# Mixture of experts on one core: token chunks of 512 columns, three units ahead, low parts in a ring of three

### What does this kernel compute?

```python
def _L1_ffn_ref(x, Wg, W1, W2, W3, b3):
    logits = jnp.einsum('bsd,de->bse', x, Wg)
    top_logits, top_idx = jax.lax.top_k(logits, TOP_K)
    top_w = jax.nn.softmax(top_logits, axis=-1)
    onehot = jax.nn.one_hot(top_idx, NUM_EXPERTS, dtype=x.dtype)
    C = jnp.sum(onehot * top_w[..., None], axis=-2)
    h = jnp.einsum('bsd,edf->bsef', x, W1)
    g = jnp.einsum('bsd,edf->bsef', x, W3) + b3
    act = jax.nn.silu(h) * g
    out = jnp.einsum('bse,bsef,efd->bsd', C, act, W2)
    return out
...
    t = t + _L1_ffn_ref(_ln_t(t), L1_ffn_Wg, L1_ffn_W1, L1_ffn_W2, L1_ffn_W3, L1_ffn_b3)
```

### What does the change do?

Chunks of 512 tokens take the place of 384: nine chunks where there were twelve, and 72 passes of an expert for 96. `hidden` runs three units ahead of `down`, and the rings of hidden values and of their high parts (`A_RING`) go from three to four. The ring of low parts stays at three, so that `split` gets a wait of its own, for the `down` that last read its buffer. The fifth chunk spans both images and is stored in two pieces. The gates' own part ahead of the chunks keeps its bands of 384.

```diff
@@ -1601,7 +1601,9 @@
 
 
 UPC = NE * FT
-AHEAD = 2
+AHEAD = 3
+WIDE = 512
+LO_RING = 3
 A_RING = AHEAD + 1
 LO_ROW = 32
 
@@ -1722,19 +1724,21 @@
                     dve.tensor_tensor(lo, t_ps[LO_ROW:GATES, c % 2, 0:BAND], lo.bitcast(F32), ALU.subtract).then_inc(lo_s, 1)
 
 
-        work = [w_f[i][:, :, :].rearrange("p u c -> p (u c)").rearrange("p (k n) -> p k n", n=BAND) for i in range(2)]
+        work = [w_f[i][:, :, :].rearrange("p u c -> p (u c)").rearrange("p (k n) -> p k n", n=WIDE) for i in range(2)]
         silu, a_f = work[0][:, 0:2, :], work[0][:, 2:2 + A_RING, :]
         gates, mix = work[1][:, 0:2, :], work[1][:, 2:4, :]
-        a_hi = sb("e_ahi", [P, A_RING, BAND], F32R, ctx)
-        a_lo = sb("e_alo", [P, A_RING, BAND], F32R, ctx)
+        a_hi = sb("e_ahi", [P, A_RING, WIDE], F32R, ctx)
+        a_lo = sb("e_alo", [P, LO_RING, WIDE], F32R, ctx)
         psum = lambda n: ctx.enter_context(nc.psum_tensor("e_" + n, [P, 2, 512], F32))
         h_ps, g_ps, z_ps, c_ps = psum("h_ps"), psum("g_ps"), psum("z_ps"), psum("c_ps")
         s = {n: sem("e_s_" + n) for n in ("h", "g", "silu", "gated", "hi", "lo", "down", "spread", "gates", "mixed", "added")}
         stored = sem("stored")
         block = ctx.enter_context(nc.Block())
 
+        NC = IMGS * TOK // WIDE
+
         def chunk(n):
-            return slice(n * BAND, (n + 1) * BAND) if isinstance(n, int) else bass.ds(n * BAND, BAND)
+            return slice(n * WIDE, (n + 1) * WIDE) if isinstance(n, int) else bass.ds(n * WIDE, WIDE)
 
         def chunks(eng, step):
             step(0, True)
@@ -1752,7 +1756,7 @@
                     if i or not isinstance(n, int) or n:
                         pe.wait_ge(s_read, UPC * n + i)
                     for k, (ws, xs) in enumerate(((w_hi, x_hi), (w_lo, x_hi), (w_hi, x_lo))):
-                        mm = pe.matmul(dst[:, i % 2, 0:BAND], ws[w][:, i, :], xs[:, chunk(n)], start=(k == 0), stop=(k == 2))
+                        mm = pe.matmul(dst[:, i % 2, 0:WIDE], ws[w][:, i, :], xs[:, chunk(n)], start=(k == 0), stop=(k == 2))
                     mm.then_inc(s_done, 1)
 
             def down(n, i):
@@ -1761,11 +1765,11 @@
                 if f == 0:
                     if e or not isinstance(n, int) or n:
                         pe.wait_ge(s["mixed"], NE * n + e)
-                    pe.matmul(c_ps[:, e % 2, 0:BAND], sel[:, e, :], gate[:, chunk(n)], start=True,
+                    pe.matmul(c_ps[:, e % 2, 0:WIDE], sel[:, e, :], gate[:, chunk(n)], start=True,
                               stop=True).then_inc(s["spread"], 1)
                 pe.wait_ge(s["lo"], UPC * n + i + 1)
                 for k, (ws, a) in enumerate(((w_hi, a_hi), (w_lo, a_hi), (w_hi, a_lo))):
-                    mm = pe.matmul(z_ps[:, e % 2, 0:BAND], ws[2][:, i, :], a[:, i % A_RING, :],
+                    mm = pe.matmul(z_ps[:, e % 2, 0:WIDE], ws[2][:, i, :], a[:, i % (A_RING if a is a_hi else LO_RING), :],
                                    start=(f == 0 and k == 0), stop=(f == FT - 1 and k == 2))
                 mm.then_inc(s["down"], 1)
 
@@ -1790,7 +1794,7 @@
                 act.wait_ge(s["h"], u + 1)
                 if i or not isinstance(n, int) or n:
                     act.wait_ge(s["gated"], u)
-                act.activation(silu[:, i % 2, :], h_ps[:, i % 2, 0:BAND], ACT.Silu).then_inc(s["silu"], 1)
+                act.activation(silu[:, i % 2, :], h_ps[:, i % 2, 0:WIDE], ACT.Silu).then_inc(s["silu"], 1)
 
             def round_unit(n, i):
                 u = UPC * n + i
@@ -1803,7 +1807,7 @@
                 act.wait_ge(s["spread"], NE * n + e + 1)
                 if e or not isinstance(n, int) or n:
                     act.wait_ge(s["mixed"], NE * n + e)
-                act.activation(gates[:, e % 2, :], c_ps[:, e % 2, 0:BAND], ACT.Copy).then_inc(s["gates"], 1)
+                act.activation(gates[:, e % 2, :], c_ps[:, e % 2, 0:WIDE], ACT.Copy).then_inc(s["gates"], 1)
 
             def step(n, more):
                 for i in range(UPC):
@@ -1830,13 +1834,15 @@
                 if not isinstance(n, int) or u >= A_RING:
                     dve.wait_ge(s["lo"], u + 1 - A_RING)
                 dve.wait_ge(s["g"], u + 1)
-                dve.scalar_tensor_tensor(a_f[:, i % A_RING, :], g_ps[:, i % 2, 0:BAND], b3_sb[:, i:i + 1], silu[:, i % 2, :],
+                dve.scalar_tensor_tensor(a_f[:, i % A_RING, :], g_ps[:, i % 2, 0:WIDE], b3_sb[:, i:i + 1], silu[:, i % 2, :],
                                          ALU.add, ALU.mult).then_inc(s["gated"], 1)
 
             def split(n, i):
 
                 dve.wait_ge(s["hi"], UPC * n + i + 1)
-                dve.tensor_tensor(a_lo[:, i % A_RING, :], a_f[:, i % A_RING, :], a_hi[:, i % A_RING, :].bitcast(F32),
+                if i >= LO_RING or not isinstance(n, int) or n:
+                    dve.wait_ge(s["down"], A_RING - LO_RING + UPC * n + i)
+                dve.tensor_tensor(a_lo[:, i % LO_RING, :], a_f[:, i % A_RING, :], a_hi[:, i % A_RING, :].bitcast(F32),
                                   ALU.subtract).then_inc(s["lo"], 1)
 
             def weigh(n, e):
@@ -1844,7 +1850,7 @@
                 dve.wait_ge(s["gates"], NE * n + e + 1)
                 if e or not isinstance(n, int) or n:
                     dve.wait_ge(s["added"], NE * n + e)
-                dve.tensor_tensor(mix[:, e % 2, :], z_ps[:, e % 2, 0:BAND], gates[:, e % 2, :],
+                dve.tensor_tensor(mix[:, e % 2, :], z_ps[:, e % 2, 0:WIDE], gates[:, e % 2, :],
                                   ALU.mult).then_inc(s["mixed"], 1)
 
             def ahead(n, i):
@@ -1881,12 +1887,16 @@
 
         @block.sync
         def _(sp):
-            for img in range(IMGS):
-                with sp.Fori(0, BANDS) as b:
-                    sp.wait_ge(s["added"], NE * (img * BANDS + b + 1) + 1)
-                    cols = bass.ds(b * BAND, BAND)
+            for n in range(NC):
+                sp.wait_ge(s["added"], NE * (n + 1) + 1)
+                at = n * WIDE
+                while at < (n + 1) * WIDE:
+                    img = at // TOK
+                    end = min((n + 1) * WIDE, (img + 1) * TOK)
+                    cols = slice(at - img * TOK, end - img * TOK)
                     sp.dma_start(out[img][:, cols], t[:, img, cols]).then_inc(stored, 16)
-            sp.wait_ge(stored, 16 * NC)
+                    at = end
+            sp.wait_ge(stored, 16 * (NC + 1))
 
 
 
```

### What does the profiler show before the change?

The page is one execution under the profiler, slowest core; times in us unless marked ns, Lnnn a source line. Parts: engine busy times, 40 slices in busy tenths (PEclk is TensorE's granted clock), DMA queues, the critical chain, the costliest instruction groups (busy, mean ns, idle before and its releaser), DMA issues. The chain is left out here.

```text
span 3085.0 us, 51909 instructions
## 1 busy us (share of the span) xinstructions
PE 2742.2 (89%) x16268; PEld 1849.2 (60%) x16268; DVE 2009.1 (65%) x3845; ACT 1448.3 (47%) x2349; POOL 277.9 (9%) x330
## 2 busy tenths in 40 slices
PE   6878778689999998999999998999999969999999
PEld 5768667445555555555545554555545458888888
DVE  4453351467676776767767766667767567777777
ACT  2353451435444444444444444444445445555555
POOL 1001010300000000000000000000000011111111
PEclk9889878779999999999999999999999958999999
DMA  3431421500000000000000000000000000000000
GB/s 125 86 52 47 77 40 25 204 11 3 12 13 7 9 13 4 11 13 6 11 11 12 5 12 12 4 12 9 7 9 1 1 1 4 6 3 5 5 5 6
DMA packets 111682, 69.15 MB, mean 22 GB/s; under 512 B 79928, under 2 KB 106360, under 8 KB 110496
## 3 DMA queue, kind: packets, MB, share of 16 engines
q1 hardware_dynamic: 108896, 55.30, 7.9%
q0 software_dynamic: 2304, 10.77, 2.2%
q10 hardware_dynamic: 288, 0.48, 0.0%
HBM read 45.16 MB, written 22.10 MB: 22 GB/s over the span
## 5 line engine op out<-in xcount | busy, mean ns | idle before, releaser
L1454 ACT ACTIVATE a_p<-a_s,a_bias_s 128x768 f32<-128x768 f32 (+1 forms) x912 | 744.0, 864 | 721.7 <-PE a_s L1338 476.7
L1523 DVE TENSOR_REDUCE a_tm<-a_m 128x6 f32<-128x768 f32 x864 | 826.9, 957 | 234.5 <-PE a_m L1322 220.9
L1348 PE MATMUL a_o<-a_p,a_v 128*64 128x384 f32 x3456 | 667.2, 503 | 0.3 <-ACT a_p L1454 0.3
L1322 PE MATMUL a_m<-a_k_hl,a_q_hh 64*128 64x384 f32 x1728 | 349.1, 401 | 126.9 <-DVE a_tm L1523 109.9
L1333 PE MATMUL a_s<-a_q_hh,a_k_hl 128*128 128x384 f32 x1728 | 414.9, 357 | 10.9 <-issue 9.7
L1322 PEld LDWEIGHTS a_m<-a_k_hl,a_q_hh 64*128 64x128 f32 x1728 | 164.6, 187 | 405.7 <-DVE a_tm L1523 394.8
L1348 PEld LDWEIGHTS a_o<-a_p,a_v 128*64 128x64 f32 x3456 | 206.1, 136 | 253.9 <-issue 242.5
L1333 PEld LDWEIGHTS a_s<-a_q_hh,a_k_hl 128*128 128x128 f32 x1728 | 291.1, 189 | 75.3 <-issue 61.2
L1338 PE MATMUL a_s<-a_q_lm,a_k_hl 64*128 64x384 f32 x1728 | 282.1, 395 | 0.0
L1303 POOL TENSOR_TENSOR tok<-tok,a_ho 128x384 f32<-128x384 f32 x96 | 96.4, 1004 | 1791.9 <-DVE a_ho L1560 1791.9
L1833 DVE SCALAR_TENSOR_TENSOR e_wf<-e_g_ps,e_b,e_wf 128x384 f32<-128x384 f32 x288 | 178.0, 618 | 113.2 <-ACT e_wf L1793 85.2
(11 more groups left out here) (234 smaller groups left out, 4023.7 us busy)
## 6 DMA issues: line engine op xcount, KB each, us to landing
n_k<-qk_store SPq DMA_DIRECT2D x36, 192.0 KB, 5.6
n_q<-qk_store POOLq DMA_DIRECT2D x36, 192.0 KB, 9.1
v_store<-v_sb SPq DMA_DIRECT2D x6, 1152.0 KB, 5.1
a_v<-v_store SPq DMA_DIRECT2D x16, 432.0 KB, 4.5
e_wf<-w SPq DMA_DIRECT2D x3, 1536.0 KB, 9.8
a_q_lm<-max_store SPq DMA_DIRECT2D x192, 1.5 KB
t<-x SPq DMA_DIRECT2D x2, 1152.0 KB, 7.1
qk_store<-c_k_hi SPq DMA_DIRECT2D x12, 192.0 KB, 1.9
```

Source lines behind the costliest of these rows:

```text
L1322: mm = pe.matmul(m_ps[:, k, 0:BAND], q_hh[b][rows(k), tile(qt)], every_other(k_hl[b], k, group), start=True, stop=True)
L1348: mm = pe.matmul(o_ps[k * HALF:(k + 1) * HALF, 0, 0:BAND], vh[a][:, 2 * j + k, :], probs[:, 2 * ring(a, g) + k, :], start=(j == 0), stop=( ...
L1454: ins = act.activation(probs[:, 2 * ring(a, g) + first:2 * ring(a, g) + last, :], s_ps[:, 2 * (g % 2) + first:2 * (g % 2) + last, 0:BAND], ...
L1523: dve.tensor_reduce(to, m_ps[:, :, 0:BAND].rearrange("p b (t x) -> p b t x", x=TILE), AX.X, ALU.max).then_inc(s["max_read"], 1)
```

### How long did it take before?

| What | Value |
|---|---|
| Time, median of 3 runs | 3094.04 us (3086.75 to 3094.15) |
| Time of the profiled execution | 3087.17 us |
| Its span | 3085.0 us |
| First product of the experts' chunks | at 2555.94 us |
| TensorE busy, 2700 to 2800 us | 94.50 us |
| VectorE busy, 2700 to 2800 us | 79.09 us |
| ScalarE busy, 2700 to 2800 us | 56.13 us |
| GpSimd busy, 2700 to 2800 us | 18.33 us |
| Granted TensorE clock, 2550 to 2558 us | 0.50 |
| Granted TensorE clock, 2600 to 3000 us | 1.00 |
| `split` (L1839, VectorE), mean of 288 | 739 ns |
| `weigh` (L1847, VectorE), mean of 96 | 551 ns |
| GpSimd's add (L1878), mean of 96 | 1017 ns |

### Faster or slower?

The edit saved 1.8% of the run time.

| What | Before | After |
|---|---|---|
| Time, median of four executions each | 3092.63 us | 3037.81 us |
| Ratio of the times, 95% interval | | 0.9824 [0.9803, 0.9845] |
| Span of the profiled execution | 3085.0 us | 3034.9 us |
| First product of the experts' chunks | 2555.94 us | 2556.94 us |
| From that product to the end of the span | 529.1 us | 478.0 us |

The kernel is 54 us faster (0.0176 x 3092.63; the interval is 48 to 61 us). In the two profiles, whose spans differ by 50.1 us, the experts' stage is 51.1 us shorter and the stages ahead are 1.0 us longer.

A forecast was written before the change was run, and what follows sets the result against it. TensorE was taken to set the experts' pace, stopped once per expert. 96 x 5.50 = 528 us becoming 72 x 6.4 = 461 us saves 67 us, less 4 us given back: 3031 us, from 3012 to 3052 us.

The forecast's parts named there:

- The main cause: Experts' stage: TensorE stops once per expert for VectorE's low part, about 0.59 us idle of 5.50 us.
- The third unit ahead: Experts' order: nine more products put about 2 us more between a low part and its use, hiding the delay.
- GpSimd's add as the cause of the delay: VectorE's low part: 0.549 us, up to 1.275 us when GpSimd's add of about 1.02 us runs beside it.
- the step of a 512-column product: TensorE's expert products: 0.228 us a step with 0.015 us fixed, at most 0.234 us; 6.4 to 6.55 us per expert.
- 67 us for the experts: Experts' stage: 96 passes of 5.50 us, 528 us, become 72 of 6.4 us, 461 us.
- 4 us for a longer start and tail: Experts' stage: 4 us of the gain given back for a longer start and tail and for leftover waits.
- VectorE just under TensorE: VectorE per expert at 512 columns: 5.4 us if scaled wholly, plus 0.8 to 1.0 us of GpSimd's delay.
- The feared loss of the clock: TensorE: a fifth of 2016 denser products at half clock adds 81 us, giving 3112 us; slower had chance 0.03.

### Why was the prediction right in its cause and direction, and 7 us too low?

**The main cause.** The kernel is 54 us faster because TensorE no longer stops once per expert for a low part that GpSimd's add has delayed. Before, an expert's 28 products of 384 columns took 5.49 us (the mean of 72 experts from 2600 to 3000 us), where they take 4.93 us without the stop, with three units ahead at the same width. So 0.56 us was the stop and the slow restart behind it, 96 x 0.56 = 54 us; the prediction had 0.59 us, from one expert. After, an expert takes 6.53 us, 28 steps of 0.233 us without a gap, and TensorE's weight loads wait for low parts 1.0 us in all.

**The third unit ahead is enough by itself, and the prediction named it.** It had said that an extra unit of nine products would put about 2 us more between a low part and its use. With three units ahead and the chunks left at 384, the kernel took 3044.92 us against 3092.45 us (0.9845 [0.9823, 0.9866]), the stage was 48.7 us shorter, and the waits of TensorE's weight loads for low parts fell from 54.6 to 0.8 us. That is some 5 us less than the stop was worth, as the stage's start and tail grew from 2 us (529.1 - 96 x 5.49) to 7 us (480.4 - 96 x 4.93). The whole change shortened the stage by 51.1 us. The delay itself was not removed: beside the add one low part still took 1.16 us.

**GpSimd's add as the cause of the delay was right.** With the add of the kernel before cut to 48 of 384 columns (the rest of each expert's result left out), the longest low part fell from 1.275 to 0.560 us and the stage by 35.9 us. A stop of about 0.13 us per expert remained at two units ahead (the stage of 493.2 us against 480.4 with three), which the prediction had not mentioned. In the trace of that run a low part comes behind the next unit's bias step, and that behind the next unit's Silu and `h`, so the order of VectorE's and ScalarE's work fits it; another order was not tried. How the add stretches a low part shows in the trace of the kernel before: the add ran from 2701.58 to 2702.60, and the low part that was taken up at 2701.86 ended at 2703.02, 0.42 us past the add's end, while the bias step, which reads one operand from PSUM, kept its 0.62 us beside the add. The Trainium skill, page "SBUF — State Buffer", section "Who interferes with whom", says that a VectorE instruction with two SBUF inputs contends with a GpSimd instruction that reads SBUF. Of such a pair, says the Trainium skill in the same page's section "Summary: rules for kernel authors", the one that comes second is blocked until the first has ended. The trace agrees but for a small part: a low part takes 0.549 us alone and needed 0.42 us behind the add, so some 0.13 us of it had passed beside it.

**What the width gives was not separated in the prediction.** With chunks of 512 and two units ahead the stage was 37.9 us shorter, so each part removes most of the stop and their gains overlap instead of adding up (48.7 and 37.9 against 51.1). The width helps the stop because, counted from the end of the weighing, the low part comes 0.42 us later and TensorE's products last 0.77 us longer. On top of three units ahead it brings only the difference of 480.4 and 478.0 us, 2.4 us in these profiles: 96 experts of 4.93 us are 473 us, and 72 of 6.53 us are 470. The medians of the two kernels are 7 us apart (3044.92 and 3037.81), but their executions overlap (3039.59 to 3046.91, and 3031.58 to 3040.98), so that the width is worth more than 2 or 3 us is not shown.

**The term that was mis-sized is the step of a 512-column product.** The prediction took some 0.015 us of the 0.1754 us step as a fixed cost, from the halved clock's step of 0.32 us, which is 384 columns at 1.2 GHz; so it forecast 0.213 + 0.015 = 0.228 us and saw 0.234 us only as a bound. Measured were 0.2331 us, nearly in proportion to the columns, with 0.002 to 0.005 us fixed. 2016 products x 0.005 us are 10 us. With the measured periods the prediction's 67 us for the experts becomes 96 x 5.49 - 72 x 6.53 = 57 us. Its 4 us for a longer start and tail were too few: these grew from 2 us to 8 us (478.0 - 72 x 6.53), so 57 - 6 = 51 us, what the stage gave in the profiles. The kernel's 54 us is the difference of two medians, and the stages ahead of the experts, unchanged code, vary by several us between executions. By the stage alone 3094.04 us would have become 3043 us; that 3037.81 us, inside the range of 3012 to 3052 us, came nearer to the forecast is luck of that kind.

**VectorE was put too close to its limit.** The prediction had VectorE just under TensorE; the trace shows it busy 80.77 us of 100 where TensorE is busy all of them. The prediction had scaled whole durations by 4/3, but the low part went from 0.549 to 0.682 us and the bias step from 0.618 to 0.751 (factors 1.24 and 1.22), and the add beside it cost 3 x (0.876 - 0.682) = 0.58 us per expert in place of 0.8 to 1.0. This error changed nothing, since TensorE bounds the stage either way.

**The feared loss of the clock did not come.** The prediction's way to a slower kernel was that the denser products cost the granted clock. That clock stayed at 1.00 from 2600 to 3000 us although TensorE was busy without a break.

### What carries over to other kernels?

A once-per-group stop of the busiest engine is priced by its period against its back-to-back pace (5.49 against 4.93 us here), and it goes when the slack in the order outgrows the delay, even if the delay stays. When two parts of a change both cover one stop, their gains overlap; the larger alone is close to the whole. A product's cost at another width is better taken in proportion to the columns, unless two widths at the same clock show a fixed share.

### What did the runs show of the hardware that was not expected?

- At a granted clock of 1.00 the fp32r products stepped by 0.1754 us at 384 columns and 0.2331 us at 512, which is 0.451 ns for a column (0.0577 us for 128) and only some 0.002 us fixed; with the 0.176 us that the step of 384 columns is in the mean of 80 experts with three units ahead it is 0.446 ns and 0.005 us. At the halved clock of the stage's start the steps were 0.32 and 0.43 us, as 1.2 GHz gives. So doubling the clock shortened the step to 0.55 and not to 0.50 of it; why was not tested. The Trainium skill, page "TensorE: Matmul & The Clock Gate", section "Wait — 56ns, not 53.3ns?", gives exactly N / 1.2 GHz at the low level and N / 2.4 GHz plus about 2.5 ns at the high one, 215.7 ns for 512 columns. The trace agrees at the low level and on the smallness of the fixed share; at the high level it shows 17 ns more, and the measurement decides here.
- A wait costs TensorE more than its length. Before, the product behind a stop was followed after 0.28 us and not 0.176 (the mean of 73 stops from 2600 to 3000 us); with chunks of 512 and two units ahead after 0.34 us and not 0.233 (54 stops). That is some 0.1 us on top of each stop, about half of the 0.23 us that the stop cost at 512 columns, and most of the 0.13 us that it cost at 384 with the short add.
